# Group norm's spread ahead of the maxima of the last pair, on VectorE

### What does this kernel compute?

```python
x = x + L0_conv_ref(_gn(x), ...)       # group norm (32 groups), then 8x8-window softmax attention, 12 heads
t = to_tokens(x)
t = t + L1_attn_ref(_ln_t(t), ...)     # layer norm, then linear attention with feature maps
t = t + L1_ffn_ref(_ln_t(t), ...)      # layer norm, then 4 experts with gelu, top 2 mixed

def _gn(v, G=32, eps=1e-05):
    g = v.reshape(B_, H_, W_, G, C_ // G)
    m = mean(g, axis=(1, 2, 4)); s = var(g, axis=(1, 2, 4))
    return ((g - m) / sqrt(s + eps)).reshape(v.shape)
```

### Which lines change?

The spread moves one place up.

In VectorE's order of an iteration `gn_spread_of` now stands ahead of the maxima of pair 3 where it stood behind them. No operation is added, removed or resized, and the other engines' orders are as they were. Both steps are in an iteration together 14 times.

```diff
                 when(attend, max_parts, k, u, 2)
                 when(tail_b, copy_fold, *b)
                 when(drained, gate_compare, 0)
+                when(norm, gn_spread_of, *n)
                 when(attend, maxima, k, u, 3)
-                when(norm, gn_spread_of, *n)
                 when(tail_b, residual2, *b)
                 when(norm, gn_var_of, *n)
                 when(tail_a, residual1, *a)
```

### Where does the old version spend its time?

How to read it: one execution, slowest core, us unless ns; L and a number is a source line. 1 busy time by engine, 2 the same in 40 slices (tenths; PEclk the granted TensorE clock), 3 DMA queues, 4 the chain that set the end, 5 groups by cost and what they waited for, 6 DMA issues and landing times.

```text
span 730.1 us, 19890 instructions
## 1 busy us (share of the span) xinstructions
PE 636.0 (87%) x6885; PEld 485.6 (67%) x6885; DVE 534.9 (73%) x1332; ACT 472.3 (65%) x843; POOL 135.3 (19%) x178
## 2 busy tenths in 40 slices
PE   1557878799898988988989868999999999999996
PEld 0234656586677766766768656677777777777774
DVE  6334578577778787788775695797888887878875
ACT  1234567557666776666665626877777777777773
POOL 5111143222323223223131131000000000000100
PEclk9999689879999999999996978999999999999998
DMA  2467524554455445555434003122122222222220
GB/s 43 95 122 148 89 68 94 82 98 83 89 86 104 90 99 95 86 109 103 97 75 71 2 1 90 44 54 59 54 54 54 54 59 57 57 54 54 54 54 22
DMA packets 53452, 52.99 MB, mean 73 GB/s; under 512 B 38761, under 2 KB 48811, under 8 KB 51884
## 3 DMA queue, kind: packets, MB, share of 16 engines
q1 hardware_dynamic: 53420, 52.57, 35.1%
HBM read 39.24 MB, written 12.71 MB: 71 GB/s over the span
## 4 chain that ended last, share of the span: by engine, by line
PE 68%; DVE 15%; issue 5%; SPq 4%; DMA 3%; ACT 3%; POOL 2%; DVEq 0%; ACTq 0%; POOLq 0%
PE ps L797 12%; PE ps L799 12%; PE ps L798 12%; PE ps L690 4%; SPq L393 4%; PE ps L669 3%; DMA k_split<-parts_dram 3%; PE ps L752 2%; PE ps L762 2%; PE ps L642 2%; DVE neg_max L1187 2%; PE ps L736 2%; PE ps L722 2%; DVE neg_max_parts L1195 2%; DVE neg_max_parts L1197 2%
## 5 line engine op out<-in xcount | busy, mean ns | idle before, releaser
L1469 DVE TENSOR_TENSOR hidden_part<-hidden,hidden_part 128x512 fp32r<-128x512 f32 x192 | 139.6, 746 | 53.4 <-ACT hidden_part L1114 41.1
L1113 ACT ACTIVATE hidden<-ps 128x512 f32<-128x512 f32 x192 | 115.1, 600 | 62.4 <-PE ps L799 62.1
L1114 ACT ACTIVATE hidden_part<-ps 128x512 fp32r<-128x512 f32 x192 | 113.9, 593 | 0.0
L997 ACT ACTIVATE probs<-ps 128x768 f32<-128x768 f32 x64 | 51.9, 811 | 55.1 <-PE ps L690 55.1
L797 PE MATMUL ps<-in_part,up_part 97*128 97x512 f32 x192 | 78.6, 409 | 0.0
L1187 DVE TENSOR_REDUCE neg_max<-ps 128x12 f32<-128x768 f32 x64 | 61.0, 953 | 23.9 <-PE ps L669 22.3
L797 PE MATMUL ps<-hidden_part,down_part 128*96 128x512 f32 x192 | 76.7, 399 | 1.6 <-DVE hidden_part L1469 1.6
L798 PE MATMUL ps<-in_part,up_part 97*128 97x512 f32 x192 | 76.6, 399 | 0.0
L799 PE MATMUL ps<-in_part,up_part 97*128 97x512 f32 x192 | 76.2, 397 | 0.0
L799 PE MATMUL ps<-hidden_part,down_part 128*96 128x512 f32 x192 | 75.9, 395 | 0.0
L798 PE MATMUL ps<-hidden_part,down_part 128*96 128x512 f32 x192 | 75.4, 393 | 0.0
(11 more groups left out here) (161 smaller groups left out, 1254.2 us busy)
## 6 DMA issues: line engine op xcount, KB each, us to landing
mix_rows<-mix_dram SPq DMA_DIRECT2D x16, 768.0 KB, 5.1
parts_dram<-parts_room SPq DMA_DIRECT2D x32, 288.0 KB, 2.7
q_packed<-parts_dram SPq DMA_DIRECT2D x96, 96.0 KB
k_split<-parts_dram SPq DMA_DIRECT2D x192, 48.0 KB
x_in<-in_x SPq DMA_DIRECT2D x64, 48.0 KB, 4.3
x_res<-in_x SPq DMA_DIRECT2D x64, 48.0 KB, 4.2
out<-out_sb SPq DMA_DIRECT2D x64, 48.0 KB, 1.9
t_all<-in_L_ffn_w SPq DMA_DIRECT2D x2, 576.0 KB
```

What stands on the lines that cost most here:

```text
L997: act.activation(probs[p % 2][:, :, :].rearrange("p (b h) t -> p b (h t)", b=2), pT_ps, ACT.Exp, scale=SCALE).then_inc(probs_ready, 1)
L1113: act.activation(hidden[n % 4][:, :], up_ps[n % 4], ACT.Gelu).then_inc(hidden_ready, 1)
L1114: act.activation(hidden_parts[n % 4][0][:, :], up_ps[n % 4], ACT.Gelu).then_inc(hidden_part1, 1)
L1469: dve.tensor_tensor(hidden_parts[n % 4][1][:, :], hidden[n % 4][:, :], hidden_parts[n % 4][0][:, :].bitcast(F32), ALU.subtract).then_inc(h ...
```

### How long did it take before?

| | |
|---|---|
| time, median of 3 runs | 728.71 us (726.97 to 735.63) |
| time of the profiled execution, and its span | 731.8 us, 730.1 us |
| TensorE matmul busy | 636.0 us (87%) |
| VectorE busy | 534.9 us (73%) |
| ScalarE busy | 472.3 us (65%) |
| GpSimd busy | 135.3 us (19%) |
| chain that ended last, by engine | PE 68%, DVE 15%, issue 5%, SPq 4%, DMA 3%, ACT 3% |
| maxima (L1187), count and mean | 64 of 953 ns |

### What was predicted before the run?

The prediction took a chain of waits alternating between TensorE and VectorE to set the pace. 0.34 - 0.18 = 0.16 us, times 14, gave 2.2 us on 728.7, about 730.9, lowered a little to 730.3 us; range 726.5 to 734.0 us.

### Did it help?

Change in run time: +1.3%.

| | before | after |
|---|---|---|
| time, median (lowest to highest) of 42 runs each | 729.09 us (719.83 to 740.87) | 739.26 us (730.01 to 755.99) |
| ratio after / before, 95% interval | | 1.0133 (1.011 to 1.0157) |
| profiled execution: time, span, mean granted clock | 731.8, 730.1 us, 0.943 | 743.04, 741.3 us, 0.917 |
| TensorE / VectorE / GpSimd busy | 636.0 / 534.9 / 135.3 us | 648.6 / 538.1 / 138.0 us |

The kernel became slower, by 1.3%, where 730.3 us was forecast and 734.0 us was the top of the range. The ratio is taken over the fast runs alone, those within 1.5% of the fastest of their kernel; the medians of all runs give 1.0139. The profiled execution of after is longer than the median, 743.04 us at a mean clock of 0.917, where its 42 runs have 0.930, so the two traces lie further apart in the clock than the two kernels do.

The account below looks back on a forecast made before the run.

Parts of the forecast that it names:

- the clock: TensorE's granted clock: the prediction gave it no term and no size in its sum.
- VectorE stands idle for about 0.34 us: VectorE before gn_mean: free at 205.77 us, it waits for gmean until about 206.11 us, delaying everything behind the swapped steps.
- 0.18 us of it is absorbed at the first residual: VectorE's idle time at the first residual, ended by TensorE's y0: claimed to go, since y0 comes earlier; 0.18 us.
- 0.16 us at the residual and the q projection: Net delay claimed for the residual, the group norm's application and the q projection: 0.34 - 0.18 = 0.16 us per iteration.
- 14 iterations lose: Whole kernel: each of 14 iterations was to lose 0.16 us, 2.2 us in all, with the experts' stage untouched.

### Why was the prediction wrong?

The prediction said 730.3 us, a loss of a little under 2.2 us; measured were 739.26 against 729.09 us. The direction was right, the size was not. Two steps failed: the clock had no term, and the delay was followed along the wrong path.

**The main cause: TensorE was at half its granted clock for longer.** The prediction priced every term at the clock of the rows it had read, and put the clock at nothing without a reason. In the two traces the stretches at half clock grew from 78.5 to 119.5 us, from 9 to 11 in number, and of the 11.2 us between the spans 9.23 us lie in iterations that hold such stretches. It is shown by experiment: two throwaway matmuls, put into a hole of 1.15 us in which TensorE waits for the maxima of pair 0 in each iteration, left the changed kernel's iteration at 22.36 us but raised its mean clock from 0.930 to 0.961 and took it from 1.0133 to 0.994 of the time before. Most of the loss was thus not in the length of the work. Runs with equal mean clock agree, as far as these small groups go: at 0.946 the changed kernel's six runs have a median of 733.8 us and the old kernel's four 729.7 us, 4.1 us apart; at 0.937 (three runs each) it is 736.2 against 733.8 us. So some 6 to 8 of the 10.2 us between the medians go with the clock, an estimate, and the rest with the longer iteration.

In these iterations the clock falls behind a stretch in which TensorE stands idle: all eight falls of after between 105 and 400 us come 0.3 to 2.2 us behind the end of that hole, and with the hole filled there is none from 153 to 391 us. The change took away a wait of 0.37 us at gvar, but lengthened the wait for the normalised block from 0.42 to 1.04 us and added one of 0.33 us at the layer norm's transpose; without a matmul are 2.89 instead of 2.33 us of an iteration. That this added idle time is why the clock stayed down for longer is not shown. The Trainium skill, in TensorE: Matmul & The Clock Gate, section "A second HAM failure mode: psum-queue depth-cycling", describes short idle times between groups of matmuls that make the clock swing between its two levels. This case's trace agrees: no idle time of TensorE in these iterations of after is longer than 1.16 us, and the clock still fell, within about 1 us of the end of the 1.15 us hole from 192.58 to 193.73 us.

**That VectorE stands idle for about 0.34 us, since gmean is not there yet**: right in kind, a little large. From the copy of the fold to gn_mean it is 0.53 us instead of the 0.28 us from that copy to the maxima before, so 0.25 us. Making the maxima wait for gmean in the old order alone, which delays the spread as well, made the kernel 2% slower; moving gmean up on TensorE, with the change kept, brought it to 1.0049 of the time before.

**That 0.18 us of it is absorbed at the first residual, which leaves 0.16 us at the residual and the q projection**: the wrong path. The residual came only 0.03 us later and the q projection 0.02 us: there the delay was absorbed almost whole. But gn_var, which VectorE makes ahead of that residual, came 0.30 us later, and GpSimd's three powers, in a fixed order, begin with the one that needs gn_var. GpSimd started 0.29 us later and ended 0.56 us later, the first layer norm behind it on VectorE waited 0.22 us, and it and its transposes on TensorE started 0.32 us later. An iteration thus grew by 0.32 us, from 22.03 to 22.35 us, twice the forecast. With VectorE's gn_var moved ahead of the second residual it was 22.08 us, although VectorE still waited for gmean: the chain through GpSimd is what made it longer.

GpSimd's end slipped by more than its start because its last two steps grew from 0.27 and 1.08 to 0.48 and 1.21 us. The Trainium skill, in SBUF — State Buffer, section "SBUF: two separate sides", says that VectorE and GpSimd share a pair of ports under an exclusive lock, which some VectorE operations take for their whole length. The traces fit this as far as they go: the two steps are long where the addition runs on into VectorE's layer norm L1272 (also with gmean moved up on TensorE: 0.48 and 1.21 us) and short where it lies beside L1171 alone (0.29 and 1.03 us with gn_var ahead of the second residual); no run here isolates the lock.

**That 14 iterations lose**: 12 do. In the first two, which lack the tail of one or both earlier blocks, TensorE's wait for the spread really shrank, from 1.82 to 0.82 us in the first; the first copy of the fold comes 2.26 us sooner. Without the 9.23 us the two traces give a cost of 12 x 0.32 - 2.26 + 0.39 = 2.0 us, an estimate from one execution each. That the forecast of 2.2 us lies near it is luck: an iteration loses twice what was forecast, and the gain of the first two was not foreseen.

**What stays open.** Filling the hole shows that the clock falls for want of work in that hole, and that a long iteration alone does not bring it down: the highest mean clock, 0.961, goes with 22.36 us. But the hole is as long in the old kernel, so why the changed one stays at half clock for longer is open. It is not shown which of the idle times that the change lengthened matters, nor whether it is their length or the moments at which the holes now come. One matmul of 240 columns in the wait for the block brought the idle time to 2.32 us, the level of before, but left the ratio at 1.011; total idle time alone does not decide. Nor does a higher clock show in the time of every kernel: the same two matmuls in the old kernel's hole raised its mean clock from 0.943 to 0.956 and left the ratio at 0.9994 (0.9946 to 1.0042).

### What carries over to other kernels?

Price a moved operation on every chain that leaves the step behind it: here the slack was looked up on the way through TensorE, and the delay went through GpSimd. Before an operation is put ahead of another in an engine's fixed order, look up when its input is ready; if it comes 0.25 us too late, the engine idles and the work it could have done is behind it. Where TensorE's granted clock changes in the page of before, a change of a few tenths of a microsecond per iteration can move the time by more than its own length (10.2 us here, against 12 x 0.32 = 3.84 us), and filling TensorE's holes is worth a try: here it paid in the changed kernel, and not clearly in the old one.

### What did the runs show of the hardware that was not expected?

- Work added to TensorE made the kernel faster: two matmuls of 240 columns in each of 15 iterations took the changed kernel from 1.0133 to 0.994 of the time before, as the mean granted clock went from 0.930 to 0.961. In the old kernel the clock went from 0.943 to 0.956, and the ratio was 0.9994.
- The clock fell to half behind holes of about 1.15 us, and then stayed there from some 3.4 us (194 to 198 us in the trace after) up to about 17 us (286 to 304 us). In the changed kernel with its hole filled, ten waits of 1.05 us between 153 and 391 us were not followed by a fall.
- GpSimd's addition on 128x4 elements took 0.20 to 0.48 us and its power on them 1.01 to 1.21 us, the longer ones where the addition ran on into VectorE's layer norm L1272; no run isolates the cause.
